# Two mixed layers on one core: the second layer's chunks over 16 expert rounds in place of 13

**Trace summary.** The page is one execution under the profiler, slowest core; times in us unless marked ns, Lnnn a source line. Parts: engine busy times, 40 slices in busy tenths (PEclk is TensorE's granted clock), DMA queues, the critical chain, the costliest instruction groups (busy, mean ns, idle before and its releaser), DMA issues.

```text
span 641.4 us, 7070 instructions
## 1 busy us (share of the span) xinstructions
PE 561.4 (88%) x1762; PEld 258.6 (40%) x1762; DVE 482.1 (75%) x627; ACT 334.0 (52%) x542; POOL 338.5 (53%) x330
## 2 busy tenths in 40 slices
PE   0008999999999979989999999999999877999996
PEld 0003444444445424434444444444444333444443
DVE  5897997997975768998899999621211178999983
ACT  5264654745632143556565533244651379898872
POOL 5876575774842757666778775611204843433200
PEclk9999999999999989999999999999999979999999
DMA  6547367255300654375658975996413954775753
GB/s 234 167 139 250 121 224 246 99 185 209 125 23 34 225 183 131 103 208 166 190 157 249 296 237 145 283 324 213 126 61 66 171 100 90 128 136 129 158 108 114
DMA packets 85669, 105.14 MB, mean 164 GB/s; under 512 B 44608, under 2 KB 56512, under 8 KB 82176
## 3 DMA queue, kind: packets, MB, share of 16 engines
q1 hardware_dynamic: 59440, 67.98, 34.7%
q0 software_dynamic: 9488, 24.39, 16.0%
q10 hardware_dynamic: 16704, 12.33, 6.5%
HBM read 72.43 MB, written 22.54 MB: 148 GB/s over the span
## 4 chain that ended last, share of the span: by engine, by line
PE 63%; DVE 11%; issue 9%; POOL 9%; ACT 5%; DMA 2%; ACTq 1%; POOLq 0%; DVEq 0%
PE bank L1066 21%; PE bank L1108 11%; PE bank L1176 8%; PE bank L1142 7%; PE bank L1050 4%; PE bank L985 4%; DVE both L1230 3%; PE bank L1033 3%; PE bank L964 3%; POOL both L580 2%; DVE fwd L1209 2%; POOL src L568 2%; POOL slot_rows L619 2%; DVE fwd L1212 1%; POOL both L585 1%
## 5 line engine op out<-in xcount | busy, mean ns | idle before, releaser
L1066 PE MATMUL bank<-wexp,work 128*128 x368 | 167.4, 599 | 4.6 <-issue 4.6
L1230 DVE RECIPROCAL both<-both 128x512 f32<-128x512 f32 x32 | 107.1, 3348 | 7.9 <-POOL both L580 7.9
L1066 PEld LDWEIGHTS bank<-wexp,work 128*128 128x128 f32 x368 | 68.9, 192 | 84.2 <-issue 84.2
L568 POOL TENSOR_TENSOR src<-src,kT 128x512 f32<-128x512 f32 x32 | 41.3, 1289 | 92.2 <-ACT src L706 83.4
L1108 PE MATMUL bank<-wexp,work 128*128 x184 | 82.7, 593 | 0.0
L1256 DVE SCALAR_TENSOR_TENSOR work<-work,bank 128x512 f32<-128x512 f32 x39 | 26.5, 680 | 66.7 <-ACT work L725 66.5
L1142 PE MATMUL bank<-region,wexp 128*128 128x512 bf16 x256 | 60.4, 388 | 5.2 <-ACT wexp L899 4.1
L1033 PE MATMUL bank<-region,wexp 128*128 128x512 f32 x128 | 60.1, 614 | 0.0
L1176 PE MATMUL bank<-region,wexp 128*128 128x512 bf16 x256 | 57.9, 379 | 1.6 <-DVE wexp L1424 1.6
L1050 PE MATMUL bank<-region,wexp 128*128 128x512 f32 x128 | 57.6, 593 | 0.0
L725 ACT ACTIVATE work<-bank 128x512 f32<-128x512 f32 x39 | 23.1, 592 | 59.1 <-PE bank L1066 31.3
(11 more groups left out here) (160 smaller groups left out, 969.7 us busy)
## 6 DMA issues: line engine op xcount, KB each, us to landing
wexp<-in_expert_w_dram SPq DMA_DIRECT2D x24, 1024.0 KB, 6.0
slot_rows<-work SPq DMA_DIRECT2D x24, 256.0 KB, 4.0
work<-slot_rows ACTq DMA_DIRECT2D x92, 64.0 KB, 3.7
slot_out<-work ACTq DMA_DIRECT2D x23, 256.0 KB, 4.4
kT<-in_ft_dram SPq DMA_DIRECT2D x19, 256.0 KB, 2.6
tx<-in_xt_dram SPq DMA_DIRECT2D x16, 256.0 KB, 2.8
work<-in_w1t_dram SPq DMA_DIRECT2D x16, 256.0 KB, 3.1
work<-in_w2t_dram SPq DMA_DIRECT2D x16, 256.0 KB, 3.9
```

Source lines behind the costliest of these rows:

```text
L568: g.tensor_tensor(out=src[:, 1], in0=src[:, 0], in1=kT[:, n % 3], op=ALU.mult).then_inc(s_pre, 1)
L1066: last = mm(ps[:, :], xeT[:, s % 2, k, :], wexp[:, bass.ds(at + (m_ * KC + k) * F, F)], start=k == 0, stop=k == KC - 1)
L1230: v_.reciprocal(h_den, h_den).then_inc(s_rec, 1)
```

**Old kernel.**

| what | value |
|---|---|
| time, median of 3 | 642.1 us (639.55 to 642.96) |
| the profiled execution: time; span | 643.17 us; 641.4 us |
| PE busy | 561.4 us (88%) |
| DVE, ACT, POOL busy | 482.1, 334.0, 338.5 us |
| granted TensorE clock, mean | 0.986 of full speed |
| chain that ended last | PE 63%, DVE 11%, issue 9%, POOL 9% |

**Task.**

```python
def cond(r, k, v, w, u, time_emb):          # r = x, k = v = fside
    tf = sigmoid(sum(time_emb, -1))
    decay = exp(-exp(w)) * (0.5 + 0.5 * tf)
    ek = exp(minimum(k, 30)); ekv = ek * v
    nf, df = scan(a = a * decay + ekv, b = b * decay + ek)      # forward
    nb, db = the same scan, reversed
    euk = exp(minimum(u + k, 30))
    num, den = nf + nb - ekv + euk * v, df + db - ek + euk
    return sigmoid(r) * (num / maximum(den, 1e-8)) * (0.8 + 0.2 * tf)

def ffn0(x):                                 # 8 experts, one for each row
    e = argmax(x @ router_w); xs = x * sigmoid(max(x @ router_w))
    out[row] = (silu(xs @ gate_w[e]) * (xs @ up_w[e])) @ down_w[e]
    return out + (silu(x @ sg) * (x @ su)) @ sd

def bitlinear(x, w):
    rms = rsqrt(maximum(mean(w * w), 1e-5))
    wq = clip(round(w * rms), -1, 1) / rms
    scale = 127 / maximum(max(abs(x), -1), 1e-5)
    return (clip(round(x * scale), -128, 127) / scale) @ wq.T

x = x + ffn0(cond(x, fside, fside, w0, u0, cond_512))
x = x + bitlinear(gelu(bitlinear(cond(x, ...), w1)), w2)        # 512 -> 2048 -> 512
```

**Modification.** Three expert rounds (3, 7 and 11) get no chunk, so the 13 chunks go into rounds 0 to 15. Each round turns at most one quotient: rounds 0 to 11 turn quotients 0 to 11, round 12 none, rounds 13 to 16 turn 12 to 15. The ternary units of the first matrix move from rounds 14 to 19 to rounds 16 to 21, three a round as before.

```diff
     FIRST = 4
     STEPS_A = NT + FIRST + 1
     REST = 2
+    HOLD = (3, 7, 11)
     KSP = NCH + 3
...
         if z < NCH:
             return z
-        n = z - REST
+        s = z - STEPS_A
+        if s in HOLD:
+            return None
+        n = z - REST - len([h for h in HOLD if h < s])
         return n if NCH <= n < 2 * NCH else None
...
         if s < 8:
             return [2 * s, 2 * s + 1]
-        return [u for u in range(3 * s - 26, 3 * s - 23) if u < NU] if s >= 14 else []
+        return [u for u in range(3 * s - 32, 3 * s - 29) if u < NU] if s >= 16 else []
 
     def ratios_of(s):
 
-        return [s] if s < 2 else [2 * s - 2, 2 * s - 1] if s < 4 else [s + 2] if s + 2 < NCH else []
+        return [s] if s < 12 else [s - 1] if 13 <= s <= NCH else []
```

**After the run.** The kernel now needs 0.95% less time.

The changed kernel takes 635.29 us (median of 6 runs, 634.72 to 636.95), the kernel before 641.84 us beside it; the ratio is 0.9905, interval 0.9883 to 0.9926. The change is worth 6.5 to 7.8 us.

The account below looks back on a forecast made before the run. TensorE was taken to set the pace of the expert rounds; 4.6 us of idle time and 1.8 us for the slow product, together 6.4 us, come off 642.1 us: about 635.7 us, range 630.5 to 640.5 us.

Parts of the forecast that it names:

- The two turns in rounds 2 and 3 cost pauses: Rounds 2 and 3: the second turn waits for ScalarE's copy of the first; single turns save 4.6 us of TensorE idle time.
- The slow product: Round 2, behind the pause: a product takes 5.39 us against 3.60 us; if the pause causes it, 1.8 us goes too.
- VectorE would not take it back: From round 3: hidden rows ready at 290.93 us, TensorE there at about 291.5 us; rounds without a chunk give VectorE slack.
- The ternary units two rounds later cost nothing: End of the rounds: the last unit moves from 480.25 to about 501.7 us, still ahead of the last product's copy at 510.37 us.
- The way to a slower kernel that was named: Ternary units' loads fall behind by two rounds, holding the final stage 13 us longer: about 649 us; chance of slower 0.06.

**Why the prediction held in its time, and which of its terms did not.**

The prediction was 635.7 us, in a range of 630.5 to 640.5 us; 635.29 us was measured. The main cause of the outcome is that TensorE, which sets the pace of the expert rounds, no longer stands still in them: its idle time there fell from 7.38 to 2.47 us, and six breaks fewer in its stream of products and turns saved about 0.24 us each besides, together 6.37 us of the 6.4 us by which the span fell in the profiled execution. In a second profiled execution of the changed kernel the rounds took 7.94 us less than before, 5.19 us of it idle time. Two parts of the change share this. With single turns but no empty rounds the kernel took 638.53 us, 4.1 us below the kernel before (642.6 us); with the empty rounds as well it took 634.81 us, 3.7 us less again. With the empty rounds but two turns it took 640.84 us, 1.6 us below the kernel before (642.39 us).

**The two turns in rounds 2 and 3 cost pauses.** It held. The prediction said that the second turn of a round waits for ScalarE's copy of the first out of the same PSUM tile, and that 1.60 + 1.60 + 0.48 + 0.90 = 4.6 us of idle time goes with it. In the trace after, all four are gone. With two turns put back into these rounds and the empty rounds kept, the kernel took 640.84 us, and pauses of 1.70, 1.64, 0.48 and 0.90 us stood there again. The size was that of one execution: in one with two turns in these rounds, where only the ternary units had been moved, the four pauses were 0.48, 1.05, 0.48 and 0.89 us, 2.9 us in all, as ScalarE's copy was not late there. The wait keeps the first turn from being overwritten before it is copied. The Trainium skill, PSUM — Partial Sum Buffer, section "PSUM bank collisions raise a hardware error", has a rule that asks for it too: guard PSUM by bank and quadrant with semaphores, since an engine reading a bank and TensorE writing it must not meet. The trace of the kernel before agrees: the copy ended at 282.38 us, and the second turn started at 282.52 us. By that rule a second bank would spare the wait; no run here tried it.

**The slow product, 5.39 - 3.60 = 1.8 us.** This term came in only in part. The prediction took the slow product of round 2 as a consequence of the pause there and counted its 1.8 us as saved. In the first profiled execution of the changed kernel (636.71 us) the same 5.39 us stands in round 1, behind pauses of 1.63 and 0.84 us, so the term saved nothing there: a pause that the prediction had not counted kept it. In the second (634.92 us) round 1 still has pauses of 1.25 and 0.94 us, but the slow product is gone. The second is likely the usual case. The four profiled executions, of all kernels run, without a slow product in the rounds show a mean granted clock of 0.989, the four with one 0.981 to 0.987; of the changed kernel 10 of 12 executions show 0.989, of the kernel before 3 of 31. That is inferred from the clock, since only two of the twelve were traced.

That a pause is its cause fits all traces: each slow product among the rounds stood right behind a pause, and with the pause of round 1 removed (empty rounds at 0, 4 and 8) none was left. But not each pause brought one. The five slow products stood behind idle times that add up to 2.47 to 3.34 us; behind those of 2.34 us or less there was none. No run changed the length of a pause alone.

**What the sum left out.** The prediction had the empty rounds only as slack that keeps VectorE from taking the gain back, and put two things at nothing without a reason: the 0.44 and 0.77 us of idle time in rounds 10 and 12 of the kernel before, and the 0.24 us that each break in TensorE's stream costs besides its idle time. These are 1.2 and 1.5 us. In rounds 10 and 12 VectorE's hidden rows were ready only 1.59 and 1.64 us before TensorE took them, against 6.36 us in round 4, and no trace with empty rounds has these pauses; but the rows name no releaser, so it is not shown that VectorE caused them. Against these the pause of round 1 came out 0.9 us longer in the first trace after (0.74 before, 1.63 us after). So that the sum met the 6.4 us of that trace is in part luck: one term saved nothing there, and two that it lacked made up for it.

**VectorE would not take it back.** It held, and the empty rounds are the reason. The prediction reckoned hidden rows at 290.93 us against a TensorE ready at 291.5 us; in the trace after they were ready at 290.29 us, and TensorE took them at 292.76 us. The margin it reckoned was none, though: in no trace does the product behind the hidden rows start sooner than 1.55 us after VectorE ends them, so with the forecast times it would have waited for some 0.5 us, by an estimate from these numbers. It did not come to that because the hidden rows ended 2.90 us before that product in the trace after (1.73 us in the second execution). Without the empty rounds VectorE needs 11.39 us a round against 11.18 us on TensorE, so it becomes the pace as soon as the two-turn pauses are gone: the product started 1.55 to 1.62 us after the hidden rows in each of rounds 1 to 7, seven rounds took 11.51 us each, and the kernel 3.7 us more. In the kernel before, the pauses in rounds 2 and 3 had given VectorE the lead that hid this: in round 4 its hidden rows were ready 6.36 us before TensorE took them.

**The ternary units two rounds later cost nothing.** It held. The last unit ended at 494.04 us (about 501.7 us was forecast), ahead of the copy of the last product at 502.68 us, and the kernel before with this part alone took 642.05 us against 642.39 us. The way to a slower kernel that was named, loads falling behind by two rounds, did not come.

**What stays open.** Behind each first pause stands a second one, called "issue": 0.84 to 0.94 us in round 1, 0.89 to 1.64 us behind a second turn. In round 1 it goes with the hidden rows: the product starts 1.56 to 1.65 us after VectorE ends them in every trace with this pause. What fills that time is not shown. The product's weights are addressed by a value read from a table; no run separated that read from the rest.

**What to carry to other kernels.**

A pause of the engine that sets the pace costs more than its idle time: read the row behind it too, for a restart and a slow product. Taking such a pause away makes the next engine the pace if its own round is longer (11.39 against 11.18 us here), so the two are best changed together: remove the wait, and spread the other engine's work over more rounds, with some left empty. Then look for the pause that is left: moving the empty round to where VectorE was late, with the turns set to match, brought 630.64 us against 642.39 us before.

**What the runs showed of the hardware.**

The slow product is the clock. In windows of the traces (us, busy time of PE, PEld, DVE, ACT and POOL with counts, granted clock, DMA share, GB/s), the first from the stage ahead of the rounds, behind a pause of 4.44 us, the second within the slow product of round 2, the third behind it, all of the kernel before:

```profile
236.00:239.00 3.00, 3.00 (x5) 1.10 (x4) 2.97 (x3) 2.85 (x4) 0.06 (x1) 0.50 0.00 0
...
284.80:288.00 3.20, 3.20 (x5) 1.45 (x6) 3.20 (x4) 0.76 (x2) 0.96 (x1) 0.61 1.03 287
289.00:293.00 4.00, 4.00 (x11) 1.73 (x10) 3.90 (x5) 1.96 (x3) 3.50 (x5) 1.00 0.50 132
```

And within the slow product of round 1 in the changed kernel:

```profile
269.20:272.00 2.80, 2.80 (x5) 1.25 (x6) 2.73 (x4) 1.71 (x3) 2.24 (x4) 0.64 0.45 93
```

At 0.50 the clock is at its lower level, 1.2 of 2.4 GHz; 0.61 and 0.64 are windows in which it is there for most of the time, and a few us later it is back at 1.00. In the last stage, pauses of 1.84 and 0.68 us stood in both profiled executions of the changed kernel; in the first the clock fell behind them (0.67 from 528 to 532 us), in the second it did not (1.00). The Trainium skill, TensorE: Matmul & The Clock Gate, Part 1, says that the throttled state is the default, released by activity, and that the number of slow matmuls at a kernel's start varies from run to run of one kernel. The traces show the like within the kernel: in two executions of the changed kernel a slow product stood in round 1 or nowhere in the rounds.
